# Attention and a mixture of experts on one core: expert weights loaded during attention, and late scatters spread over the tiles

### Which function is being tuned?

```python
x = x + attn(layernorm(x), ctx, ctx, mask, W_out)          # 16 heads of 32, 128 keys; x is 2 x 2048 x 512
x = x + ffn(layernorm(x), proj_w, anchors, routing_temp, w1, w2)

def attn(query, key, values, mask, W_out):
    energy = einsum('nqhd,nkhd->nhqk', q, k); energy = where(mask == 0, -1e20, energy)
    return einsum('nhqk,nkhd->nqhd', softmax(energy / sqrt(512)), v).reshape(N, Q, 512) @ W_out.T

def ffn(x, proj_w, anchors, routing_temp, w1, w2):          # 6 experts, the best 2 of each token
    q = tanh(einsum('btd,ed->bte', x, proj_w) / 0.3)
    logits = -(6.0 - einsum('btd,ed->bte', q, anchors)) * 0.5 / clip(routing_temp, 0.1)
    topk_logits, topk_idx = top_k(logits, 2)
    expert_weights = einsum('btke,btk->bte', one_hot(topk_idx, 6), softmax(topk_logits))
    h = gelu(einsum('btd,edh->bteh', x, w1))                # w1: 6 x 512 x 256, w2: 6 x 256 x 512
    return einsum('bteh,ehd,bte->btd', h, w2, expert_weights)
```

### What does the change do?

The layout of attention's buffers is turned so that each group of weights lies over buffers that fall free early: w1L over xin, xn and one third of qT, w2L over the key buffers, w1H over qT, mT and prob, w2H over the context and the softmax's buffers. All six w1 are now loaded in step 34, four w2 in step 38, and the last two w2 in step 42. The zero fills move to step 41 (S_END - 1) and go by a semaphore of their own. ScalarE's roundings start in step 42 (two, then three in each of steps 43 and 44, four behind), VectorE's subtractions in step 43 (two, then two in step 44, eight behind, two after each tile of block 7's residual). The first four xg loads are issued together, ahead of block 7's stores, and no longer wait for its projection. The scatters of blocks 5, 6 and 7 no longer go eight in a row: each slot has the two of one tile, in four successive slots for a block, and block 4's wait for the projections of block 7 one tile at a time. The arithmetic is the same. Left out below are the declaration of the semaphore pad_ready, the index changes that follow from splitting qT and prob, and the order of a few small buffers.

```diff
-        att_base = cursor[0]
-        qT = sb("qT", [P, 3, kchunks, blk])
...
+        assert unit_bytes == 4 * halves * emb == 4 * blk * 2 == 4 * kchunks * blk // 2
+        w1L_base = cursor[0]
+        cursor[0] += unit_bytes
         xin = sb("xin", [P, 4, emb])
+        qT2 = sb("qT2", [P, kchunks, blk])
         xn = sb("xn", [P, 2, emb])
+        w2L_base = cursor[0]
+        kfT = sb("kfT", [P, batches, kchunks, P])
+        qT0 = sb("qT0", [P, kchunks, blk])
+        nmhl = sb("nmhl", [P, 2, 4, P])
         kT = sb("kT", [P, batches, kchunks, P])
-        kfT = sb("kfT", [P, batches, kchunks, P])
         selT = sb("selT", [P, batches, kchunks, P], F32R)
-        assert cursor[0] <= att_base + 4 * 2 * EXPERTS * kchunks * HID
-        cursor[0] = att_base + 4 * 2 * EXPERTS * kchunks * HID
-        prob = sb("prob", [P, 2, hpg, blk])
+        w1H_base = cursor[0]
...
+        qT1 = sb("qT1", [P, kchunks, blk])
+        mT = sb("mT", [P, 2, blk], F32R)
+        prob0 = sb("prob0", [P, hpg, blk])
+        prob1 = sb("prob1", [P, hpg, blk])
+        w2H_base = w1H_base + EXPERTS * unit_bytes
+        ctok = sb("ctok", [P, batches, emb])
         rden = sb("rden", [P, 2, blk])
         newton = sb("newton", [P, 2, blk])
...
+        assert w2L_base - w1L_base == w1H_base - w2L_base == cursor[0] - w2H_base == EXPERTS * unit_bytes
+        qT, prob = [qT0, qT1, qT2], [prob0, prob1]
         less = sb("less", [P, blk])
...
-        cursor[0] = att_base
+        cursor[0] = w1L_base
+        w1L = sb("w1L", [P, EXPERTS, kchunks, HID], F32R)
+        w2L = sb("w2L", [P, EXPERTS, halves, emb], F32R)
         w1H = sb("w1H", [P, EXPERTS, kchunks, HID], F32R)
-        w1L = sb("w1L", [P, EXPERTS, kchunks, HID], F32R)
         w2H = sb("w2H", [P, EXPERTS, halves, emb], F32R)
-        w2L = sb("w2L", [P, EXPERTS, halves, emb], F32R)
-        assert cursor[0] <= att_end
...
+
+
+        w_all = [(z, e) for z in range(2) for e in range(EXPERTS)]
+        UPPER_STEP = {S_LAST - 2: w_all[0:2], S_LAST - 1: w_all[2:5], S_LAST: w_all[5:8]}
+        UPPER_LAST = w_all[8:]
+        LOWER_STEP = {S_LAST - 1: w_all[0:2], S_LAST: w_all[2:4]}
+        LOWER_LAST = [w_all[4:6], w_all[6:8], w_all[8:10], w_all[10:12]]
...
+        def late_tile(i, k):
+
+            j = TPI * i + k - SPAN + 1 if isinstance(i, int) else -1
+            n = nblk - LATE + j // SPAN
+            return (n, j % SPAN) if j >= 0 and j % SPAN < 4 and n < nblk else None
...
+            def fill_up(b):
+
+                sp.wait_ge(pad_ready, b + 1)
+                if b == 0:
+                    sp.wait_ge(s_zero, 1)
+                sp.load(row_regs, tab_pad[0:1, b, :])
+                for e in range(EXPERTS):
+                    row = sp.snap(row_regs[e], min_val=0, max_val=batches * rows - P)
+                    sp.dma_start(xs_d[bass.ds(row, P), :], zeros[:]).then_inc(pad_zero[b], 16)
+
+            def load_w1(e):
+                sp.dma_start(w1L[:, e, :, :].bitcast(F32), w1[e, :, :].rearrange("(k p) h -> p k h", p=P)).then_inc(wr_in[e], 16)
+
+            def load_w2(e):
+                sp.dma_start(w2L[:, e, :, :].bitcast(F32), w2[e, :, :].rearrange("(j p) d -> p j d", p=P))\
+                  .then_inc(wr_in[EXPERTS + e], 16)
+
             def attention(s):
+                if s == L_KEY + 4 * (nblk - 2):
+
+                    sp.wait_ge(xn_done, ntile)
+                    sp.wait_ge(xt1_ready, ntile)
+                    sp.wait_ge(sc_ready, hpg * 4 * (nblk - 2))
+                    for e in range(EXPERTS):
+                        load_w1(e)
+                if s == L_KEY + 4 * (nblk - 1):
+
+                    sp.wait_ge(mx_ready, hpg * ntile)
+                    sp.wait_ge(sc_ready, hpg * 4 * (nblk - 1))
+                    sp.wait_ge(mt_ready, nblk)
+                    for e in range(4):
+                        load_w2(e)
+                if s == S_END - 1:
+                    fill_up(0)
                 if s == S_END:
                     sp.wait_ge(sc_ready, hpg * ntile)
-                    sp.wait_ge(mx_done, hpg * ntile)
-                    sp.wait_ge(qT_done, ntile)
-                    for e in range(EXPERTS):
-                        sp.dma_start(w1L[:, e, :, :].bitcast(F32), w1[e, :, :].rearrange("(k p) h -> p k h", p=P))\
-                          .then_inc(wr_in[e], 16)
+                    for e in range(4, EXPERTS):
+                        load_w2(e)
...
-            sp.wait_ge(s_zero, 1)
-            fill_up(0)
-            sp.wait_ge(atL_done, ntile)
-            for e in range(EXPERTS):
-                sp.dma_start(w2L[:, e, :, :].bitcast(F32), w2[e, :, :].rearrange("(j p) d -> p j d", p=P))\
-                  .then_inc(wr_in[EXPERTS + e], 16)
-            for t in range(3):
-                store_rows(INSIDE, t)
             scattered_all(0)
             sp.wait_ge(pad_zero[0], 16 * EXPERTS)
-            sp.wait_ge(out_ready, ntile)
+            sp.wait_ge(tab_done, 3)
+            sp.wait_ge(out_ready, 4 * INSIDE)
             row = rows_from(0)
-            for k in range(-L_X):
+            for k in range(TPI):
                 load_rows(row[k], k, k)
-            store_rows(INSIDE, 3)
+            for t in range(4):
+                store_rows(INSIDE, t)
...
                 if isinstance(i, int) and i == LEAD:
                     scattered_all(1)
                     sp.wait_ge(pad_zero[1], 16 * EXPERTS)
+                    sp.wait_ge(tab_done, 6)
                 if live(TPI * i - L_X, tiles):
...
-                    if live(w, tiles):
+                    if live(w, tiles) and not (isinstance(w, int) and w < TPI):
                         load_rows(row[k], w, p)
...
             for t in range(4):
+                if t > 0:
+                    pool.wait_ge(out_ready, 4 * INSIDE + t)
                 scatter(INSIDE - 3, t)
             row_factors(INSIDE)
-            for n in range(INSIDE - 2, nblk):
-                for t in range(4):
-                    scatter(n, t)
...
+                    z = late_tile(i, k)
+                    if z is not None:
+                        pool.wait_ge(up_ready, TPI * i + k - L_UP + 1)
+                        scatter(*z)
...
                 act.wait_ge(wr_in[EXPERTS * z + e], 16)
+
+                act.wait_ge(sc_ready, hpg * ntile)
+                act.wait_ge(pv_done, ntile - 1 if z == 0 and e < 5 else ntile)
+                if z == 1 and e >= 2:
+                    act.wait_ge(raw_done, ntile)
+                    act.wait_ge(less_done, ntile)
+                    act.wait_ge(at_done, ntile)
+                    act.wait_ge(atL_done, ntile)
                 nc.scalar.activation(wH[:, e, :, :], wL[:, e, :, :].bitcast(F32), ACT.Copy).then_inc(wH_done, 1)
...
-                if s == S_LAST - 1:
-                    for e in range(2):
-                        upper(0, e)
-                if s == S_LAST:
-                    for e in range(2, EXPERTS):
-                        upper(0, e)
+                for e in UPPER_STEP.get(s, ()):
+                    upper(*e)
...
-            for e in range(EXPERTS):
-                upper(1, e)
+            for e in UPPER_LAST:
+                upper(*e)
...
+                if m == blk_per_batch - 1:
+                    dve.wait_ge(used_done, n + 1)
+                    nc.vector.tensor_copy(tab_pad[:, b, :], used[:, b, blk_per_batch, :]).then_inc(pad_ready, 1)
...
-                nc.vector.tensor_copy(tab_pad[:, b, :], used[:, b, blk_per_batch, :]).then_inc(tab_done, 1)
...
+            def lower(z, e):
+                wH, wL = (w1H, w1L) if z == 0 else (w2H, w2L)
+                dve.wait_ge(wH_done, EXPERTS * z + e + 1)
+                nc.vector.tensor_tensor(wL[:, e, :, :], wL[:, e, :, :].bitcast(F32), wH[:, e, :, :], ALU.subtract)\
+                  .then_inc(wL_done, 1)
...
+                for e in LOWER_STEP.get(s, ()):
+                    lower(*e)
                 if i >= 0:
                     residual(i, q)
...
-            def lower(z, e):
-                wH, wL = (w1H, w1L) if z == 0 else (w2H, w2L)
-                dve.wait_ge(wH_done, EXPERTS * z + e + 1)
-                nc.vector.tensor_tensor(wL[:, e, :, :], wL[:, e, :, :].bitcast(F32), wH[:, e, :, :], ALU.subtract)\
-                  .then_inc(wL_done, 1)
-
-            lower(0, 0)
-            lower(0, 1)
-            residual(INSIDE, 0)
-            lower(0, 2)
-            lower(0, 3)
-            residual(INSIDE, 1)
-            lower(0, 4)
-            residual(INSIDE, 2)
-            lower(0, 5)
-            residual(INSIDE, 3)
-            moments(INSIDE)
-            for e in range(EXPERTS):
-                lower(1, e)
+            for t in range(4):
+                residual(INSIDE, t)
+                if t == 3:
+                    moments(INSIDE)
+                for e in LOWER_LAST[t]:
+                    lower(*e)
...
-            pe.wait_ge(tab_done, 4)
+            pe.wait_ge(tab_done, 3)
```

(63 more changed lines are left out.)

### Where does the old version spend its time?

One profiled execution on the slowest core, in us unless ns is written; L12 is line 12 of the kernel. 1 busy time (PEld: TensorE's weight loads), 2 busy tenths in 40 slices (PEclk: granted clock), 3 DMA queues, 4 the chain that ended last, 5 costly groups with the idle time before them and its releaser, 6 DMA issues.

```text
span 735.9 us, 15131 instructions
## 1 busy us (share of the span) xinstructions
PE 615.2 (84%) x4628; PEld 468.5 (64%) x4629; DVE 452.1 (61%) x968; ACT 342.3 (47%) x646; POOL 295.0 (40%) x434
## 2 busy tenths in 40 slices
PE   5989999999999998877759898979999999996000
PEld 4765565666666654446548787969899888885000
DVE  4857766666776757457854454665455677656465
ACT  4547855666677565756364444323333333331000
POOL 5425756464465657666703022210002223222664
PEclk9779999999999999998869899989999999999555
DMA  5311222222222332338865355545797888886787
GB/s 175 100 30 44 87 87 87 87 87 87 73 77 98 115 116 100 129 118 310 297 263 176 136 176 173 180 170 182 252 301 237 278 266 278 291 281 199 225 250 246
DMA packets 62577, 126.25 MB, mean 172 GB/s; under 512 B 7974, under 2 KB 11046, under 8 KB 62508
## 3 DMA queue, kind: packets, MB, share of 16 engines
q1 hardware_dynamic: 52268, 91.80, 36.5%
q0 software_dynamic: 10240, 33.56, 14.4%
HBM read 69.24 MB, written 56.10 MB: 170 GB/s over the span
## 4 chain that ended last, share of the span: by engine, by line
PE 53%; issue 13%; DVE 11%; DMA 8%; POOL 6%; SPq 4%; ACT 3%; another core or an unknown queue 1%; DVEq 1%; POOLq 0%; ACTq 0%
PE ps L1438 6%; DMA y_d<-ysb 5%; PE ps L1460 4%; PE ps L1596 3%; PE ps L1483 3%; PE ps L1672 3%; PE ps L1485 3%; PE ps L1484 3%; PE ps L1674 3%; PE ps L1673 3%; PE ps L1634 3%; PE ps L1649 3%; PE ps L1650 3%; PE ps L1648 3%; PE ps L1551 2%
## 5 line engine op out<-in xcount | busy, mean ns | idle before, releaser
L767 POOL DMA_INDIRECT yg<-y_d,sidx x64 | 62.9, 983 | 182.6 <-DVE wst L1281 145.9
L1035 DVE TENSOR_REDUCE nmax<-ps 128x4 f32<-128x512 f32 x128 | 82.3, 686 | 38.9 <-PE ps L1438 38.7
L693 POOL DMA_INDIRECT xs_d<-x,place_now x64 | 65.2, 1018 | 100.2 <-DVE place_now L1100 83.8
L870 ACT ACTIVATE prob<-ps 128x512 f32<-128x512 f32 x128 | 66.1, 602 | 77.8 <-PE ps L1463 73.3
L1648 PE MATMUL ps<-w1H,xgH 128*128 x296 | 90.6, 306 | 3.8 <-DVE xgL L1305 2.5
L1650 PE MATMUL ps<-w1L,xgH 128*128 x296 | 84.2, 284 | 2.0 <-issue 2.0
L1649 PE MATMUL ps<-w1H,xgL 128*128 x296 | 84.1, 284 | 1.0 <-issue 1.0
L953 ACT ACTIVATE xgH<-ps 128x512 fp32r<-128x512 f32 x74 | 44.3, 598 | 83.4 <-PE ps L1634 71.0
L1438 PEld LDWEIGHTS ps<-kfT,qT 32*128 32x128 f32 x1024 | 68.0, 198 | 18.1 <-issue 15.1
L1438 PE MATMUL ps<-kfT,qT 32*128 32x128 f32 x1024 | 75.5, 290 | 2.0 <-DVE nmax L1035 1.5
L1318 DVE COPY ysb<-ps 128x512 f32<-128x512 f32 x74 | 51.0, 689 | 34.9 <-PE ps L1674 20.6
(11 more groups left out here) (195 smaller groups left out, 1369.5 us busy)
## 6 DMA issues: line engine op xcount, KB each, us to landing
xg<-xs_d SPq DMA_DIRECT2D x74, 256.0 KB, 4.2
y_d<-ysb SPq DMA_DIRECT2D x74, 256.0 KB
xin<-in_x SPq DMA_DIRECT2D x32, 256.0 KB, 2.8
x<-in_x SPq DMA_DIRECT2D x32, 256.0 KB, 3.6
x_d<-x SPq DMA_DIRECT2D x32, 256.0 KB
x2t<-x_d SPq DMA_DIRECT2D x16, 256.0 KB, 4.2
x2c<-x_d SPq DMA_DIRECT2D x16, 256.0 KB, 4.9
out_x<-x2c SPq DMA_DIRECT2D x16, 256.0 KB
```

What stands on the lines that cost most here:

```text
L693: nc.gpsimd.indirect_dma_start(xs_d, bass.IndirectOffsetOnAxis(ap=place_now[:, n % 2, k, t:t + 1], axis=0), x2[:, n % 4, t, :], None).then ...
L767: nc.gpsimd.indirect_dma_start(yg[:, k, z, :], None, y_d[b], bass.IndirectOffsetOnAxis(ap=sidx[:, k, z:z + 1], axis=0))\
L870: nc.scalar.activation(prob[:, v % 2, h, :], ps[:, B_SC + h, :], ACT.Exp, scale=scale).then_inc(exp_done, 1)
L1035: nc.vector.tensor_reduce(nmax[:, n % 2, :, g * hpg + h], ps[:, token_bank(v, h), :].rearrange("p (t k) -> p t k", t=4), axis=AX.X, op=ALU ...
```

### What were the times without the change?

| | us |
|---|---|
| median of 3 runs | 741.72 |
| range of the runs | 738.56 to 741.76 |
| the profiled execution's own time | 737.62 |
| its span in the profile | 735.9 |
| TensorE (PE) busy | 615.2 (84%) |
| VectorE (DVE) busy | 452.1 (61%) |
| ScalarE (ACT) busy | 342.3 (47%) |
| GpSimd (POOL) busy | 295.0 (40%) |

### What was expected?

TensorE was taken to set the pace behind both stretches. From 741.7 us the prediction took 6.7 us for the hand-over and 10 us for the scatters, giving 725 us, range 713 to 737.

### Did it help?

New time over old: 0.9701, so faster.

The changed kernel took 717.86 us (median of 4 runs, 715.51 to 721.91) against 740.68 us (4 runs, 738.56 to 741.76): a ratio of 0.9701, 95% interval 0.9646 to 0.9756. The prediction was 725 us, with a range of 713 to 737. The profiled execution took 721.91 us (span 720.2), the longest of its four.

What follows compares the result with a forecast made beforehand.

Steps and rivals of the forecast that it cites:

- The step on the scatters: Expert loop, late scatters: two per slot instead of bursts of eight win 10 us, two thirds of 15 us lost.
- the third that was held back: Expert loop: only two thirds of the 15 us counted as gain, as the same bytes still move, over four slots.
- The reason given for it: Expert loop: waits at the burst ends name an unknown releaser, so taken for work held up behind the burst of transfers.
- The strongest objection of the prediction: Scatters stall TensorE every slot; last steps' roundings and subtractions cost more than the 11.6 us wait: about 746 us; slower 0.06.
- The hand-over step: Attention to experts: the 11.6 us wait goes, projections begin up to 4.9 us later, net gain 6.7 us.
- The step that the gain reaches the end: Behind both stretches TensorE sets the pace, so the gain should reach the kernel's end; no size of its own.

### Why the total came out near the forecast, and which steps did not

**The scatters are the gain.** The late scatters of blocks 5, 6 and 7 had gone out eight in a row from GpSimd beside the expert loop, and each such run stretched one tile's slot from about 3.5 to 3.9 us to about 10 us; one tile's two scatters a slot took that away. With the bursts of eight put back into the changed kernel and everything else kept, the gain is gone (ratio to the kernel before 1.0006, interval 0.9956 to 1.0056). With the spread alone in the kernel before, 0.9763 (0.9666 to 0.9860) is reached, which cannot be told from the whole change's 0.9701 (0.9646 to 0.9756). From the first to the 28th down product of 74 the two kernels with spread scatters took 102.4 and 102.9 us, the kernel before and four kernels with runs of eight 121.1 to 122.4 us.

**The step on the scatters was right in kind and too small.** The prediction added up TensorE's idle time in three windows and the clock lost there, 15 us, and counted two thirds of it, 10 us. The change won 18.7 us there. The term was mis-sized in two ways. The windows closed while the clock was still down. In the stretches right behind them the kernel before kept TensorE busy throughout, but at a granted clock of 0.56, 0.86 and 0.65:

```profile
412.00:417.00 5.00, 5.00 (x25) 4.60 (x25) 1.38 (x2) 1.20 (x2) 0.00 (x0) 0.56 0.44 131
450.00:452.00 2.00, 2.00 (x11) 1.65 (x11) 0.71 (x3) 0.39 (x1) 0.00 (x0) 0.86 0.75 213
486.00:489.00 3.00, 3.00 (x15) 2.51 (x14) 2.56 (x6) 0.60 (x1) 0.00 (x0) 0.65 0.34 87
```

The clock lost there comes to another 3.5 us (an estimate: each length times the missing share), which makes 18.6 with the 15. Slot lengths show the same without windows, since a slot of 10.43, 10.38 or 9.84 us stands beside undisturbed ones of 3.5 to 3.9. And the third that was held back for a hold-up that spreads over the slots hardly came: the slots with two scatters are 3.46 to 4.60 us long, the routing work that lies in some of them included, and 3.46 or 3.47 us in the third group, as without scatters.

**The reason given for it was wrong.** The prediction took TensorE's lost time for work held up behind a burst of transfers. With runs of eight that wrote an eighth of each row, and likewise with an eighth of the rows, the long slots stayed at 9.8 to 10.8 us, while the DMA engines were 11% busy in one such slot with the narrow rows (39 GB/s). What counts is the run of scatters that GpSimd issues without a pause: eight in a row cost about 6 us each time, two runs of four with a pause of 1.2 us between them 1.3 and 1.6 us, and two in a row cost nothing in the third group (slots of 3.46 or 3.47 us, as without scatters). Where the two runs of four closed up to eight, the cost was 6.1 us again. Not separated is whether the number of scatters counts or the nine to ten microseconds that GpSimd spends on them; and each scatter raised its semaphore by 16 in every variant, so these completion signals are not ruled out. The strongest objection of the prediction, that scatters would hold TensorE up once per slot instead of once per burst, is answered by the same slots.

The Trainium skill ("DMA: Bandwidth & Descriptors", section "Issuing engines are not separate DMA queues") says that DMAs started by any engine run on the same 16 DMA engines and interleave. A hold-up that came from this sharing would grow with what a burst moves; the bursts of an eighth of each row, which moved 0.26 MB in place of 2.10 and cost the same, show that sharing of these engines is not what held TensorE up.

Instruction supply is no better reason. The DMA queues of the kernel before around its first long slot, 400 to 411 us:

```profile
q0 software_dynamic: 556, 1.81, 42.7%
q1 hardware_dynamic: 334, 0.60, 15.6%
```

Only data queues moved there; no instruction packet did. The Trainium skill ("Runtime: NRT & Kernel Launch", section "Instruction fetch mechanics") says that a sequencer fetches its instructions in blocks of 16 KiB on a DMA queue of its own; the trace agrees on the size for one such queue (39 packets, 0.64 MB), while the other's 30 packets of 0.25 MB in all are half as large. TensorE stalled and went on in this stretch without an instruction packet arriving.

What TensorE and ScalarE show in the stall of the kernel before is this, on the timeline:

```profile
401.60 0.28 PE L1650 MATMUL ps<-w1L,xgH 128*128 x1
...
405.42 0.37 PE L1648 MATMUL ps<-w1H,xgH 128*128 x1 [0.28 <-issue]
405.63 0.28 PE L1649 MATMUL ps<-w1H,xgL 128*128 x1
...
405.76 0.96 POOL L693 DMA_INDIRECT xs_d<-x,place_now  x1 [0.30 <-issue]
...
406.83 0.28 PE L1650 MATMUL ps<-w1L,xgH 128*128 x1 [0.92 <-issue]
...
408.30 0.38 ACT L960 ACTIVATE gel<-ps 128x256 f32<-128x256 f32 x1 [5.12 <-remote]
```

Between matmuls of one product, whose operands are all there, TensorE stands up to 0.92 us, and ScalarE starts a gelu at 408.30 whose up product ended with the first of these rows, some 6.4 us before. Both are over about 1.6 us behind the last scatter of the run, which ends at 406.72; in the third stall the late gelu starts 1.2 us before the run ends (480.79 against 482.01). So TensorE's issue and its signals to others are late towards the end of such a run and shortly behind it. By which path GpSimd does this was not tried, and stays open.

**The hand-over step: the wait went, half of the forecast gain came.** The prediction said that a wait of 11.6 us for the first w2 load would go, that 4.9 us would be given back because four subtractions on VectorE now precede the counts that release the last projections, that the other eight would fit about into the projections' 13 us, and that 6.7 us would stay. The wait did go (11.61 to 0.72 us). Counted from VectorE's newton product of step 42, the projections began after 26.8 us, against 21.8 before: 5.0 us later, as forecast. The first expert operand was ready 5.9 us earlier. But the eight subtractions did not fit: two behind each tile of the last residual, they kept VectorE until 382.4 us, 6.7 us past the projections' end. TensorE waited and then ran the first expert products at half clock (granted 0.50 from 382 to 390 us; before, 0.50 from 376 to 382 and 0.98 from 382 to 390, with its first products), so that the first down product was copied 12.8 us behind the first operand (10.3 before) and 3.4 us were left. The clock is a term that the sum lacked: in the kernel with bursts of an eighth of the rows, whose instructions are the same up to there, TensorE waited too (3.52 us busy of 6 from 376 to 382 us) but kept a granted clock of 1.00 until 390 us, and the copy came 10.2 us behind the first operand, in all 7.4 us earlier than before. In the five others with the early loads some of that stretch ran at half clock. In whole times the early loads could not be told from nothing: the kernel that has all of them and the old bursts lies between 3.3 us faster and 4.2 us slower than the kernel before. The traces put the hand-over, from step 42 to that copy, at 55.8 to 60.1 us in six kernels with early loads, and at 63.2 and 64.8 us in two without.

**The total lies inside the range in part by luck.** 6.7 + 10 us were forecast, 3.4 + 18.7 us of the difference lie in those two stretches of the traces: 3.3 us too many and 8.7 too few, which cancel in part. The step that the gain reaches the end was right: from the 28th down product to the last all kernels took 164.6 to 167.9 us.

### What carries over to other kernels?

A long run of scatters from GpSimd can hold up engines that do not wait for it; look at the length of the run, not at its bytes, and break it up by tying each part to a step of the main loop. Check in the trace that the parts stay apart: runs of four closed up to eight again where the step they waited for came early. Size a disturbance by the distance between repeated events of a loop (one copy per tile here) against undisturbed ones, and let a window end only where the clock is back. A wait of 11 us on the chain is worth what is left when its work has moved ahead of something else: here some of the same subtractions stood before the projections and the rest before the first expert product, and in five of six kernels the clock fell to half there.

### What did the hardware show that was not expected?

Eight scatters of 128 rows of 2 KB, of 128 rows of 256 bytes and of 16 rows of 2 KB, each some 0.85 to 1.08 us on GpSimd with 0.30 us between, held the expert loop up by the same 6 to 7 us. With a pause of 1.2 us after the fourth scatter it was 1.3 and 1.6 us. The granted clock of TensorE in attention differed by execution at the same instructions: six kernels that are alike up to step 42 had 0.91 to 0.98 over 100 us with 94.8 to 96.2 us busy, and took 272.6 to 279.2 us from step 12 to step 42.
